# A four-layer graph network: the reset product in three rounded passes, x v in fp32, target scores by transposes, two results kept in PSUM, and another order of stages

## The chip, the cores and the metric

The kernel runs on one core of a Trainium2 chip. The metric is the device time of one execution in microseconds (us), taken as the median of several runs. The engines are called as in the profile: PE (TensorE, matmuls and transposes; PEld is its weight loading), ACT (ScalarE), DVE (VectorE), POOL (GpSimd) and SP (SyncE, which issues DMAs). Each of them works through its own list of instructions in order and waits on semaphores for the others.

## The reference

32 samples `x` of 512 nodes by 128 features, and one 512x512 adjacency matrix, go through four residual layers. After each, `x = layernorm(x + layer(x))`.

```python
# layer 0: attention over the graph
A = tanh((x @ q) @ (x @ k).T / sqrt(128) / 8) * 8
A = exp(A) * adj
out = (A / sum(A, -1)) @ x @ v
# layer 1: gated edges
x_h = elu(x @ Wi + bi)
a_src, a_tgt = x_h @ We[:H, 0], x_h @ We[H:, 0]
e = sigmoid(a_tgt[:, :, None] + a_src[:, None, :] + be) * (adj + 0.005 * (adj == 0))
recv = elu(concat[e @ x_h, x_h * sum(e, -1)] @ Wn + bn)
out = concat[recv, x_h] @ Wm + bm
# layer 2: three Chebyshev terms of the adjacency, then relu
# layer 3: five steps of a gated recurrence
m = adj @ h;  u3 = h @ u3_w.T + u3_b
z = sigmoid([m, m] @ w3_w.T + w3_b + u3)
r = sigmoid([m, m] @ w4_w.T + w4_b + u3)
hv = tanh([m, m] @ w5_w.T + w5_b + (r * h) @ u5_w.T + u5_b)
h = (1 - z) * h + z * hv
```

## The kernel before, in words

The 32 samples go through in 8 rounds of 4 slots (s = 0 to 3). A slot owns two PSUM banks, `psA[s]` and `psB[s]`, and its buffers in SBUF. Features lie on partitions in most products: `xT`, `gT` and `H` are 128x512, one column per node.

Precision is kept by splitting. A float32 tensor is copied into a rounded `fp32r` part `_hi` (by ACT), and the rest `_lo = x - hi` is formed by DVE or POOL. `three_pass` then adds up `hi hi + hi lo + lo hi` in three fp32r matmuls. Products that are not split run as one plain fp32 matmul, which shows as two records of PE in the trace.

Every engine has a hand-held list `ORDER` of stages, `name.slot`, that is repeated for each round; a `-` behind a name means that the stage belongs to the round before, so that the last steps of one round overlap with the first stages of the next. The stages that matter here, in the order in which a slot goes through them:

- `x0`, `query`, `scores01`, `scores23`, `mix` (layer 0). PE turns `x` by four transposes into `psA`, ACT and DVE split it. `stage_query` on PE makes the query product (`three_pass`) and `x v` into `psA`, which ACT copies to `xv`. ACT takes a tanh and an exponential of each of the four score tiles, `mix` multiplies them with `xv`.
- `x1`, `xh`, `gates`, `edges`, `sums1`, `agg`, `self`, `out1` (layer 1). `xh` gives `psB`; ACT makes its exponential, DVE the elu from both (`elu`). `gates` multiplies `H` with `Wn1s`, whose column 128 is the source half of `We`; ACT copies the last tile (`w_last`) and then the other three (`w`) to `xw`. PE makes the target scores as one fp32 matmul of `tgt_rows` (the target half of `We`, spread over 128 columns) with `H`. DVE forms `src_bias` from column 128. ACT takes four tanh of edges, DVE masks them, POOL adds them up.
- `x2`, `cheb01`, `cheb23`, `lap1`, `lap2` (layer 2), and `x3`, ahead of which PE runs 14 matmuls whose result is not used (`WARM`).
- for each step k = 0 to 4: `m` (adjacency product, eight passes), `uh` and `r` (into `psB`), ACT's tanh for the reset gate, DVE's `rh = (r+1) h`, `v` (candidate into `psA`, then the difference that turns `psB` into the update gate), `rh` on PE (the reset state's product with `U5`, one fp32 matmul into `psA`), ACT's tanh of `psA` into `h_new`, DVE's two instructions that give the new `H`, `t` (four transposes into `psA`), which ACT and DVE split for the next `m`. `split` on ACT and `m` on POOL split `H` itself into `xT_hi` and `xT_lo`, which `uh` reads. `v` on POOL forms `kept`, a share of the old `H`.
- `last`, `spread3`, `norm3`: the last layer norm; `spread` is DVE's statistics, `norm` ACT's four scalings, with POOL between them.

Of the kernel before, what the change touches and what calls it, by code (L numbers as in the profile page):

```python
# [23 lines left out]
F32 = mybir.dt.float32  # L24
F32R = mybir.dt.float32r
# [25 lines left out]
        r4.3- x0.0 v4.3- rh4.3- x0.1 query.0 x0.2 query.1 scores01.0 query.2 x0.3 scores01.1 scores23.0 norm3.0- scores23.1
        query.3 scores01.2 norm3.1- scores01.3 scores23.2 norm3.2- scores23.3 norm0.0 norm3.3- x1.0 norm0.1 x1.1 xh.0 norm0.2
        xh.1 x1.2 gates.0 edges.0 xh.2 gates.1 norm0.3 gates.2 x1.3 edges.1 sums1.0 xh.3 edges.2 sums1.1 self.0 gates.3 edges.3
        sums1.2 self.1 self.2 sums1.3 self.3 norm1.0 norm1.1 x2.1 norm1.2 x2.0 x2.2 norm1.3 cheb01.1 x2.3 cheb01.0 cheb01.2
# [1048 lines left out]
```

## Time and profile before

| | |
|---|---|
| time, median of 3 runs | 1966.28 us (1962.49 to 1971.65) |
| profiled execution | 1967.26 us, its span 1965.2 us, granted clock 0.982 of full |
| busy share of the span | PE 94%, PEld 73%, DVE 70%, ACT 68%, POOL 47% |
| one round, first `x0` transposes to those of the next | 238.30 us (992.9 to 1231.2, the fifth of eight) |

The span runs from the first to the last instruction, and about 2 us of an execution lie outside it. PE's ends are modelled, so that a matmul row is longer than the time PE needs for it: what PE needs is read from one row's start to the next one's start. ACT and DVE may start an instruction while the last one still drains, so that starts count there too. The rows are below.

### The profile page before, as it was taken

What the parts mean: (1) busy time and instruction counts of PE and PEld (TensorE: products, weight loads), DVE (VectorE), ACT (ScalarE), POOL (GpSimd) and SP (SyncE); (2) the same over time, 40 slices, a digit from 0 to 9 for tenths busy, and PEclk for the clock granted to TensorE, in tenths of its full rate; (3) what the DMA queues carried; (4) which work ended last, traced back from release to release, by engine and by line L of the source; (5) the groups of instructions that cost most, each with busy time, mean ns of one, the idle gap of its engine ahead of it and who ended that gap; (6) DMA issues with size and microseconds to landing.
All of it is one profiled execution on the core that took longest, in us unless ns stands there. A gap on an engine that the chain in (4) does not pass through costs nothing.

```text
span 1965.2 us, 26575 instructions
## 1 busy us (share of the span) xinstructions
PE 1839.3 (94%) x9419; PEld 1435.2 (73%) x9419; DVE 1370.4 (70%) x3054; ACT 1344.1 (68%) x2689; POOL 922.9 (47%) x1009
## 2 busy tenths in 40 slices
PE   2999999899998999889998999989999899999997
PEld 2767777777867778587785877858777677776775
DVE  6776668766687667876678666876667766677666
ACT  0756678576775768667685667856668566685666
POOL 2364445444364443744446444463443544545445
PEclk6999999999999999999999999999999999999998
DMA  2000001000010000100000000100001000000000
GB/s 71 23 1 1 1 1 44 1 1 1 6 38 1 1 1 12 33 1 1 1 17 28 1 1 0 44 1 1 1 1 44 1 1 1 1 23 1 1 1 23
DMA packets 13479, 20.94 MB, mean 11 GB/s; under 512 B 2720, under 2 KB 5024, under 8 KB 13216
## 3 DMA queue, kind: packets, MB, share of 16 engines
q1 hardware_dynamic: 10768, 18.68, 2.8%
q8 instruction: 76, 1.25, 0.3%
q10 hardware_dynamic: 2576, 0.53, 0.1%
q14 instruction: 59, 0.48, 0.1%
HBM read 10.82 MB, written 8.39 MB: 10 GB/s over the span
## 4 chain that ended last, share of the span: by engine, by line
PE 76%; DVE 12%; ACT 6%; POOL 3%; issue 2%; DMA 0%; DVEq 0%; SPq 0%; ACTq 0%; POOLq 0%
PE psA L1016 7%; PE psA L1017 7%; PE psA L1048 7%; PE psB L845 5%; PE psA L840 5%; PE psB L847 5%; PE psB L846 5%; DVE E L711 4%; PE psA L846 4%; PE psA L847 4%; PE psA L845 4%; PE psA L916 3%; PE psB L916 3%; PE psB L1042 2%; PE psB L1040 2%
## 5 line engine op out<-in xcount | busy, mean ns | idle before, releaser
L388 POOL TENSOR_TENSOR S<-S,H 128x512 f32<-128x512 f32 x160 | 210.4, 1315 | 365.0 <-ACT S L531 365.0
L383 POOL TENSOR_TENSOR xT_lo<-H,xT_hi 128x512 fp32r<-128x512 f32 x160 | 215.8, 1361 | 156.8 <-ACT xT_hi L539 109.8
L1016 PE MATMUL psA<-adjT_hi,nh_hi 128*128 128x512 f32 x640 | 266.1, 416 | 7.4 <-DVE nh_lo L637 6.7
L429 ACT ACTIVATE X<-X,shift,rstd 128x128 f32<-128x128 f32 x512 | 212.0, 508 | 65.1 <-POOL shift L359 64.7
L1017 PE MATMUL psA<-adjT_hi,nh_lo 128*128 128x512 f32 x640 | 252.7, 395 | 0.0
L794 DVE SCALAR_TENSOR_TENSOR E<-E,H 128x512 f32<-128x512 f32 x160 | 139.0, 873 | 128.5 <-ACT E L525 128.5
L354 POOL TENSOR_TENSOR neg_mean<-zero_cols,mv 128x4 f32<-128x4 f32 x128 | 43.0, 336 | 314.2 <-DVE mv L654 314.2
L529 ACT ACTIVATE E<-psB,z_bias 128x512 f32<-128x512 f32 x160 | 110.5, 691 | 81.5 <-PE psB L1042 81.5
L637 DVE TENSOR_TENSOR gT_lo<-psA,gT_hi 128x512 fp32r<-128x512 f32 x160 | 107.2, 682 | 78.1 <-ACT gT_hi L521 78.1
L1048 PE MATMUL psA<-E,u5T 128*128 128x512 f32 x320 | 161.0, 593 | 0.0
L1016 PEld LDWEIGHTS psA<-adjT_hi,nh_hi 128*128 128x128 f32 x640 | 120.3, 188 | 46.5 <-DVE nh_lo L637 17.1
L525 ACT ACTIVATE E<-psB,r_bias 128x512 f32<-128x512 f32 x160 | 109.6, 690 | 56.4 <-PE psB L847 55.0
L799 DVE SCALAR_TENSOR_TENSOR E<-E 128x512 f32<-128x512 f32 x160 | 121.1, 757 | 36.5 <-ACT E L535 36.5
L357 POOL TENSOR_TENSOR rstd<-rstd,neg_half 128x4 f32<-128x4 f32 x128 | 138.4, 1081 | 10.0
L1017 PEld LDWEIGHTS psA<-adjT_hi,nh_lo 128*128 128x128 f32 x640 | 120.4, 188 | 27.7 <-issue 3.8
L637 DVE TENSOR_TENSOR nh_lo<-psA,nh_hi 128x512 fp32r<-128x512 f32 x128 | 88.1, 688 | 70.0 <-ACT nh_hi L544 68.9
L521 ACT CAST gT_hi<-psA 128x512 fp32r<-128x512 f32 x160 | 91.5, 588 | 54.7 <-PE psA L1017 52.8
L803 DVE SCALAR_TENSOR_TENSOR H<-E,S 128x512 f32<-128x512 f32 x160 | 118.7, 742 | 5.5
L535 ACT ACTIVATE E<-psA,hv_bias 128x512 f32<-128x512 f32 x160 | 109.9, 687 | 16.9 <-PE psA L1048 16.8
L943 PE MATMUL psA<-E,U 128*128 128x512 f32 x256 | 115.1, 592 | 0.0
L647 DVE BATCH_NORM_STATS2 stat<-X 128x6 f32<-128x128 f32 x512 | 111.5, 280 | 3.8
L711 DVE SCALAR_TENSOR_TENSOR E<-E,edge_mask 128x512 f32<-128x512 f32 x128 | 103.7, 870 | 5.6 <-ACT E L474 5.6
(228 smaller groups left out, 5306.6 us busy)
## 6 DMA issues: line engine op xcount, KB each, us to landing
xin<-in_x SPq DMA_DIRECT2D x32, 256.0 KB, 3.0
out<-X SPq DMA_DIRECT2D x32, 256.0 KB, 2.0
E<-in_adj SPq DMA_DIRECT2D x1, 1024.0 KB, 6.1
E<-in_L_gnn_w_w SPq DMA_DIRECT2D x3, 128.0 KB, 6.4
E<-in_L_gnn_weight SPq DMA_DIRECT2D x1, 192.0 KB, 7.2
E<-in_L_gnn_u_w SPq DMA_DIRECT2D x2, 64.0 KB, 7.7
Wm_sb<-in_L_gnn_Wm ACTq DMA_DIRECT2D x1, 128.0 KB, 7.5
E<-in_L_gnn_q SPq DMA_DIRECT2D x1, 64.0 KB, 5.8
```

Of the source, the lines that this page charges most:

```text
L383: nc.gpsimd.tensor_tensor(xT_lo[s][:, :], H[s][:, :], xT_hi[s][:, :].bitcast(F32), ALU.subtract).then_inc(pool_done[s], 1)
L388: nc.gpsimd.tensor_tensor(kept[s], kept[s], H[s][:, :], ALU.mult).then_inc(pool_done[s], 1)
L429: last = nc.scalar.activation(X[s][:, t, :], X[s][:, t, :], ACT.Identity, scale=rstd[s][:, t:t + 1], bias=shift[s][:, t:t + 1])
L637: return nc.vector.tensor_tensor(lo, src, hi.bitcast(F32), ALU.subtract)
L711: nc.vector.scalar_tensor_tensor(out=E[s][:, t, :], in0=E[s][:, t, :], scalar=1.0, in1=edge_mask[:, t, :], op0=ALU.add, op1=ALU.mult).then ...
L794: nc.vector.scalar_tensor_tensor(out=rh[s], in0=r_gate[s], scalar=1.0, in1=H[s][:, :], op0=ALU.add, op1=ALU.mult).then_inc(vector_done[s], 1)
L845: nc.tensor.matmul(dst, w_hi, m_hi, start=start, stop=False)
L846: nc.tensor.matmul(dst, w_hi, m_lo, start=False, stop=False)
L847: return nc.tensor.matmul(dst, w_lo, m_hi, start=False, stop=stop)
L1016: nc.tensor.matmul(psA[s][:, :], hi, adjT_hi[:, m, :], start=(m == 0), stop=False)
L1017: last = nc.tensor.matmul(psA[s][:, :], lo, adjT_hi[:, m, :], start=False, stop=(exact and m == TILES - 1))
L1048: nc.tensor.matmul(psA[s][:, :], U5[:, :], rh[s], start=False, stop=True).then_inc(product[s], 1)
```

## The change

Six things change.

1. **Reset state's product.** `stage_rh` on PE becomes three fp32r passes with `U5_hi` and `U5_lo`. For them ACT copies `rh` into `xT_hi` (stage `rsplit`) and POOL subtracts into `xT_lo` (stage `rsplit`, too); the first two passes wait for ACT alone, the third for POOL.
2. **x v.** The twelve fp32r passes over 128 columns become four fp32 matmuls of `H` with `v_sb`. For them ACT copies the turned `x` from `psA` into `H`, behind its split in `x0`; DVE's `x0` waits for that copy.
3. **Target scores.** `Wn1s` gets a 130th column, the target half of `We`, so that `gates` makes these scores, too; `edges` on PE is four transposes of that column spread over 128, and waits for the second copy (`w`) where it waited for the first.
4. **src_bias** is formed by ACT, right ahead of its tanh, and no longer by DVE.
5. **PSUM.** The exponentials of both elus go to the slot's other PSUM bank, and the candidate `h_new` stays in `psA`; each was in SBUF.
6. **Order.** All four lists are new. They are also cut at another place: those of PE, ACT and DVE begin further back in the recurrence of the round before, POOL's begins behind it.

The piece of PE's list around the last reset products of a round:

```diff
-        uh4.2- r4.2- t4.0- rh4.1- m4.3- v4.2- t4.1- x0.0 rh4.2- uh4.3- r4.3- x0.1 v4.3- t4.2- rh4.3- query.0 x0.2 query.1 t4.3-
+        m4.2- uh4.2- v4.1- t4.0- t3.3- r4.2- x0.0 rh4.1- v4.2- m4.3- rh4.2- t4.1- uh4.3- r4.3- x0.1 v4.3- t4.2- query.0 x0.2
```

The candidate's place, and POOL's new stage:

```diff
-        h_new = [E[s][:, 2, :] for s in range(SLOTS)]
+        h_new = [psA[s][:, :] for s in range(SLOTS)]
...
+            def stage_rsplit(s, r, k):
+
+                pool.wait_ge(xT_hi_ready[s], XT_HIS * r + XT_HI[f"rh{k}"])
+                nc.gpsimd.tensor_tensor(xT_lo[s][:, :], rh[s], xT_hi[s][:, :].bitcast(F32), ALU.subtract).then_inc(pool_done[s], 1)
```

ACT's stages:

```diff
             def stage_x0(s, r):
                 turn(s, r, "x0")
+                nc.scalar.copy(H[s][:, :], psA[s][:, :]).then_inc(copied[s], 1)
...
-                nc.scalar.activation(U[s][:, 0:N], psB[s][:, :], ACT.Exp, bias=bi_sb[:, :]).then_inc(exp_done[s], 1)
+                nc.scalar.activation(psA[s][:, :], psB[s][:, :], ACT.Exp, bias=bi_sb[:, :]).then_inc(exp_done[s], 1)
...
             def stage_edges(s, r):
-                act.wait_ge(vector_done[s], VECTORS * r + VECTOR["src_bias"])
+                act.wait_ge(copied[s], COPIES * r + COPIED["w"])
+                nc.scalar.activation(src_bias[s][:, :].unsqueeze(2), xw[s][:, :, D:D + 1], ACT.Identity,
+                                     scale=0.5, bias=half_be[:, :]).then_inc(biased[s], 1)
+                act.wait_ge(biased[s], r + 1)
...
+            def stage_rsplit(s, r, k):
+                act.wait_ge(vector_done[s], VECTORS * r + VECTOR[f"rh{k}"])
+                nc.scalar.copy(xT_hi[s][:, :], rh[s]).then_inc(xT_hi_ready[s], 1)
```

PE's stages `query`, `edges` and `rh`:

```diff
-                    c = slice(t * P, (t + 1) * P)
-                    last = three_pass(psA[s][:, t * D:(t + 1) * D], xT_hi[s][:, c], xT_lo[s][:, c], v_hi[:, :], v_lo[:, :])
+                    last = nc.tensor.matmul(psA[s][:, t * D:(t + 1) * D], H[s][:, t * P:(t + 1) * P], v_sb[:, :],
+                                            start=True, stop=True)
...
-                pe.wait_ge(copied[s], COPIES * r + COPIED["w_last"])
-                nc.tensor.matmul(psB[s][:, :], tgt_rows[:, :], H[s][:, :], start=True, stop=True).then_inc(product[s], 1)
+                pe.wait_ge(copied[s], COPIES * r + COPIED["w"])
+                transpose_tiles(psB[s], lambda t: xw[s][:, t, D + 1:D + 2].to_broadcast([P, P])).then_inc(product[s], 1)
...
-                pe.wait_ge(vector_done[s], VECTORS * r + VECTOR[f"rh{k}"])
-                nc.tensor.matmul(psA[s][:, :], U5[:, :], rh[s], start=False, stop=True).then_inc(product[s], 1)
+                pe.wait_ge(xT_hi_ready[s], XT_HIS * r + XT_HI[f"rh{k}"])
+                nc.tensor.matmul(psA[s][:, :], U5_hi[:, :], xT_hi[s][:, :], start=False, stop=False)
+                nc.tensor.matmul(psA[s][:, :], U5_lo[:, :], xT_hi[s][:, :], start=False, stop=False)
+                pe.wait_ge(pool_done[s], POOLS * r + POOL[f"rh_lo{k}"])
+                nc.tensor.matmul(psA[s][:, :], U5_hi[:, :], xT_lo[s][:, :], start=False, stop=True).then_inc(product[s], 1)
```

The first place is PE in step 1 of the recurrence. Before, from the last pass of slot 1's `r` (`psB1`) to slot 1's product with `u5T`:

```order
L847 MATMUL psB1<-gT_hi1,Gw_lo 128x512
L1048 MATMUL psA0<-E0,u5T 128x512
L845 MATMUL psB2<-gT_hi2,Gw_hi 128x512
L846 MATMUL psB2<-gT_lo2,Gw_hi 128x512
L847 MATMUL psB2<-gT_hi2,Gw_lo 128x512
L845 MATMUL psA1<-gT_hi1,Gw_hi 128x512
L846 MATMUL psA1<-gT_lo1,Gw_hi 128x512
L847 MATMUL psA1<-gT_hi1,Gw_lo 128x512
L1040 MATMUL psB1<-gT_hi1,Gw_hi 128x512
L1041 MATMUL psB1<-gT_lo1,Gw_hi 128x512
L1042 MATMUL psB1<-gT_hi1,Gw_lo 128x512
L1048 MATMUL psA1<-E0,u5T 128x512
```

Now, from the end of slot 2's `m` to slot 0's product; slot 1's `r` lies further up, ahead of 19 more matmuls:

```order
L1033 MATMUL psA2<-adjT_hi,nh_lo1 128x512
L856 MATMUL psA3<-ident,H3 128x128 x4
L1064 MATMUL psA1<-xT_hi1,U5_hi 128x512
L1065 MATMUL psA1<-xT_hi1,U5_lo 128x512
L1067 MATMUL psA1<-xT_lo1,U5_hi 128x512
L861 MATMUL psA0<-gT_hi0,Gw_hi 128x512
L862 MATMUL psA0<-gT_lo0,Gw_hi 128x512
L863 MATMUL psA0<-gT_hi0,Gw_lo 128x512
L1056 MATMUL psB0<-gT_hi0,Gw_hi 128x512
L1057 MATMUL psB0<-gT_lo0,Gw_hi 128x512
L1058 MATMUL psB0<-gT_hi0,Gw_lo 128x512
L1064 MATMUL psA0<-xT_hi0,U5_hi 128x512
```

What was one instruction for each slot is three, and between the `r` of slot 1 and its product now stand `uh` and `r` of slot 0, `v` of slot 1, `m` of slot 2 and `t` of slot 3, where `r` of slot 2 and `v` of slot 1 stood.

The second place is ACT in layer 0 of the first round, from the first turned `x` on (in later rounds stages of step 4 stand between these). Before:

```order
L423 CAST xT_hi0<-psA0 128x512
L423 CAST xT_hi1<-psA1 128x512
L438 CAST gT_hi0<-psB0 128x512
L440 COPY xv0<-psA0 128x4x128
L423 CAST xT_hi2<-psA2 128x512
L438 CAST gT_hi1<-psB1 128x512
L440 COPY xv1<-psA1 128x4x128
L446 ACTIVATE E0<-psA0 128x512
L446 ACTIVATE E0<-psB0 128x512
L449 ACTIVATE E0<-E0 128x512 x2
L438 CAST gT_hi2<-psB2 128x512
L440 COPY xv2<-psA2 128x4x128
```

Now:

```order
L435 CAST xT_hi0<-psA0 128x512
L447 COPY H0<-psA0 128x512
L435 CAST xT_hi1<-psA1 128x512
L447 COPY H1<-psA1 128x512
L451 CAST gT_hi0<-psB0 128x512
L453 COPY xv0<-psA0 128x4x128
L435 CAST xT_hi2<-psA2 128x512
L447 COPY H2<-psA2 128x512
L451 CAST gT_hi1<-psB1 128x512
L453 COPY xv1<-psA1 128x4x128
L459 ACTIVATE E0<-psA0 128x512
L459 ACTIVATE E0<-psB0 128x512
```

A copy to `H` stands behind each split of `x`, ahead of whatever that slot or the next does.

The third place is ACT in layer 1, from the `gates` copies of slot 0 to the edges of slot 1. Before:

```order
L423 CAST xT_hi2<-psA2 128x512
L466 COPY U0<-psB0 128x129
L468 COPY U0<-psA0 128x387
L474 ACTIVATE E0<-psB0,src_bias0 128x512 x4
L462 ACTIVATE U2<-psB2,bi_sb 128x512
L466 COPY U1<-psB1 128x129
L468 COPY U1<-psA1 128x387
L429 ACTIVATE X1<-X1,shift3,rstd3 128x128 x4
L466 COPY U2<-psB2 128x129
L468 COPY U2<-psA2 128x387
L423 CAST xT_hi3<-psA3 128x512
L474 ACTIVATE E0<-psB1,src_bias1 128x512 x4
```

Now:

```order
L479 COPY U0<-psB0 128x130
L481 COPY U0<-psA0 128x390
L435 CAST xT_hi2<-psA2 128x512
L485 ACTIVATE src_bias0<-U0,half_be 128x4
L490 ACTIVATE E0<-psB0,src_bias0 128x512 x4
L479 COPY U1<-psB1 128x130
L481 COPY U1<-psA1 128x390
L441 ACTIVATE X1<-X1,shift3,rstd3 128x128 x4
L475 ACTIVATE psA2<-psB2,bi_sb 128x512
L435 CAST xT_hi3<-psA3 128x512
L485 ACTIVATE src_bias1<-U1,half_be 128x4
L490 ACTIVATE E0<-psB1,src_bias1 128x512 x4
```

Each slot's four tanh are now led by ACT's own `src_bias`, the copies of slot 0 stand ahead of the turning of slot 2's `x`, and those of slot 2 have moved behind the edges of slot 1.

## Rows read from the trace of the kernel before

**Rows 1.** Windows of round five: its four stretches, then a piece of the first.

```profile
992.90:1029.90 37.00, 37.00 (x246) 32.69 (x245) 28.97 (x85) 33.10 (x68) 14.21 (x24) 1.00 0.06 22
1029.90:1081.00 51.10, 44.28 (x215) 28.46 (x213) 42.62 (x101) 30.76 (x64) 34.47 (x37) 1.00 0.09 27
1081.00:1116.00 35.00, 32.12 (x213) 30.29 (x214) 24.48 (x74) 21.13 (x61) 11.54 (x19) 0.95 0.00 1
1116.00:1231.20 115.20, 115.11 (x506) 86.91 (x506) 71.70 (x120) 82.65 (x146) 53.41 (x46) 1.00 0.00 1
...
1010.00:1020.00 10.00, 10.00 (x68) 9.09 (x67) 5.14 (x11) 10.00 (x23) 0.00 (x0) 1.00 0.07 26
```

Its columns are the window, its length, busy us and instructions of PE, PEld, DVE, ACT and POOL, the granted clock, DMA share and GB/s.

**Rows 2.** Timeline of PE in a step: start, us, line, operation, tiles.

```profile
1138.15 1.88 PE L1048 MATMUL psA<-E,u5T 128*128 128x512 f32 x4
1139.86 0.60 PE L840 MATMUL psA<-ident,H 128*128 128x128 f32 x4
1140.22 0.48 PE L1016 MATMUL psA<-adjT_hi,nh_hi 128*128 128x512 f32 x1
...
1148.68 0.39 PE L845 MATMUL psB<-xT_hi,U_hi 128*128 128x512 f32 x1
...
1149.38 0.39 PE L845 MATMUL psB<-gT_hi,Gw_hi 128*128 128x512 f32 x1
```

**Rows 3.** Groups of instructions: busy us and mean ns, then idle time before them.

```profile
L525 ACT ACTIVATE E<-psB,r_bias 128x512 f32<-128x512 f32 x160 | 109.6, 690 | 56.4 <-PE psB L847 55.0
L794 DVE SCALAR_TENSOR_TENSOR E<-E,H 128x512 f32<-128x512 f32 x160 | 139.0, 873 | 128.5 <-ACT E L525 128.5
L539 ACT CAST xT_hi<-H 128x512 fp32r<-128x512 f32 x128 | 78.5, 619 | 15.2 <-DVE H L803 15.2
L383 POOL TENSOR_TENSOR xT_lo<-H,xT_hi 128x512 fp32r<-128x512 f32 x160 | 215.8, 1361 | 156.8 <-ACT xT_hi L539 109.8 <-ACT H L517 47.1
L388 POOL TENSOR_TENSOR S<-S,H 128x512 f32<-128x512 f32 x160 | 210.4, 1315 | 365.0 <-ACT S L531 365.0
```

**Rows 4.** Timeline of POOL and of DVE in a step.

```profile
1173.49 1.29 POOL L383 TENSOR_TENSOR xT_lo<-H,xT_hi 128x512 fp32r<-128x512 f32 x1 [1.03 <-ACT xT_hi L539]
...
1173.54 1.79 DVE L794 SCALAR_TENSOR_TENSOR E<-E,H 128x512 f32<-128x512 f32 x1
```

**Rows 5.** Timeline of PE in layer 0: x v, and the fp32 mix.

```profile
999.40 0.22 PE L845 MATMUL psA<-v_hi,xT_hi 128*128 128x128 f32 x1
...
1000.69 0.62 PE L840 MATMUL psA<-ident,xin 128*128 128x128 f32 x4
...
1023.10 1.95 PE L916 MATMUL psB<-xv,E 128*128 128x129 f32 x16
1024.81 0.48 PE L845 MATMUL psA<-gT_hi,xT_hi 128*128 128x512 f32 x1
```

**Rows 6.** Timeline of ACT in layer 0.

```profile
1008.09 0.59 ACT L423 CAST xT_hi<-psA 128x512 fp32r<-128x512 f32 x1
1008.57 0.62 ACT L446 ACTIVATE E<-psA 128x512 f32<-128x512 f32 x1
```

**Rows 7.** Chain that ended last, in layer 1: start, us, what.

```profile
1039.77 0.87 PE psB L937 x2
...
1050.62 1.16 DVE src_bias L704
...
1053.71 5.13 DVE E L711 x4
```

**Rows 8.** Timeline of ACT and DVE in layer 1, slot 0.

```profile
1039.14 0.27 ACT L466 COPY U<-psB 128x129 f32<-128x129 f32 x1 [0.30 <-PE psB L930]
...
1039.81 0.48 ACT L468 COPY U<-psA 128x387 f32<-128x387 f32 x1 [0.40 <-PE psA L932]
...
1040.33 0.28 DVE L704 TENSOR_SCALAR src_bias<-U,be_sb 128x4 f32<-128x4 f32 x1 [0.65 <-ACT U L468]
1040.73 2.42 ACT L474 ACTIVATE E<-psB,src_bias 128x512 f32<-128x512 f32 x4 [0.44 <-PE psB L937]
```

More of the change, by code:

```diff
@@ new lines @@
+        rh4.3- query.1 scores01.0 t4.3- query.2 x0.3 scores01.1 scores23.0 scores23.1 query.3 scores01.2 mix.0 scores01.3
+        scores23.2 mix.1 scores23.3 mix.2 x1.0 mix.3 x1.1 xh.0 xh.1 gates.0 x1.2 edges.0 gates.1 xh.2 x1.3 edges.1 agg.0 xh.3
+        gates.2 sums1.0 edges.2 gates.3 self.0 agg.1 sums1.1 edges.3 out1.0 agg.2 self.1 sums1.2 agg.3 self.2 out1.1 sums1.3
+        self.3 out1.2 out1.3 x2.1 x2.0 cheb01.1 x2.2 cheb01.0 cheb01.2 x2.3 cheb23.1 cheb23.0 cheb01.3 cheb23.2 cheb23.3 lap1.1
@@ L49 @@
+        rh3.0 v3.2 r3.1
     """,
     "scalar": """
[L51 to L54, printed above, removed]
@@ L62 @@
+        rh2.3 split2.2 rsplit3.0 m3.2 split2.1 v3.0 m3.1 r3.2 t2.3 rh3.0 split2.3 rsplit3.2 v3.2 r3.1 rsplit3.1 m3.3 rh3.2
+        split3.0 t3.0 v3.1 rh3.1 r3.3 m4.0 split3.2 rsplit3.3 split3.1 t3.1 r4.0 v3.3 t3.2 rsplit4.0 m4.1 rh3.3 v4.0 rh4.0
+        split3.3 r4.1
     """,
     "vector": """
[L64 to L65 removed]
@@ L66 @@
-        rh4.3- query.0 x0.2 query.1 last.3- spread3.3- query.2 x0.3 scores01.0 scores23.0 query.3 scores01.1 scores23.1 sums0.0
-        spread0.0 scores01.3 scores01.2 scores23.2 sums0.1 spread0.1 scores23.3 sums0.2 spread0.2 x1.0 sums0.3 x1.1 spread0.3
-        xh.0 xh.1 gates.0 x1.2 edges.0 xh.2 gates.1 x1.3 edges.1 gates.2 xh.3 sums1.0 edges.2 self.0 gates.3 sums1.1 edges.3
-        sums1.2 out1.0 spread1.0 self.1 self.2 sums1.3 out1.1 spread1.1 self.3 out1.2 spread1.2 out1.3 spread1.3 x2.1 x2.0 x2.2
@@ L103 @@
 XT = {"x0": 1, "x1": 2, "x2": 3}
-XT_HI = {"x0": 1, "x1": 2, "sum": 3, "x2": 4, "x3": 5, **{f"h{k}": 6 + k for k in range(STEPS - 1)}}
+XT_HI = {name: n + 1 for n, name in enumerate(
+    ["x0", "x1", "sum", "x2", "x3"] + [f"{name}{k}" for k in range(STEPS) for name in ("rh", "h")][:-1])}
 XT_HIS = len(XT_HI)
 GT = {"query": 1, **{f"m{k}": 2 + k for k in range(STEPS)}}
-COPIED = {"xv": 1, "w_last": 2, "w": 3, "x3": 4}
+COPIED = {"x0": 1, "xv": 2, "w_last": 3, "w": 4, "x3": 5}
 NH = {"x3": 1, **{f"h{k}": 2 + k for k in range(STEPS - 1)}}
@@ L191, in build @@
         S = per_slot("S", [P, 2, N])
-        U = per_slot("U", [P, TILES * DS])
-        xw = [U[s][:, :].rearrange("p (t d) -> p t d", d=DS) for s in range(SLOTS)]
+        U = per_slot("U", [P, TILES * DW])
+        xw = [U[s][:, :].rearrange("p (t d) -> p t d", d=DW) for s in range(SLOTS)]
         H = per_slot("H", [P, N])
@@ L929, in stage_gates @@
                 t = TILES - 1
-                nc.tensor.matmul(psB[s][:, 0:DS], H[s][:, t * P:(t + 1) * P], Wn1s[:, :], start=True, stop=True).then_inc(product[s], 1)
+                nc.tensor.matmul(psB[s][:, 0:DW], H[s][:, t * P:(t + 1) * P], Wn1s[:, :], start=True, stop=True).then_inc(product[s], 1)
                 for t in range(TILES - 1):
```

107 lines of the change are left out of this document (55 added, 52 removed).

## The prediction

> **What bounds the kernel now.** I read the windows of one round first, since a round repeats eight times, then starts on PE where PE is full, and the chain of work that ended last where it is not. In the recurrence (the fourth window) PE is busy for 115.11 of 115.2 us, while ACT has 82.65, DVE 71.70 and POOL 53.41 [rows 1]. PE is full in earnest there: three passes over 512 columns start 0.70 us apart in all, 0.233 us each, one right behind the other [rows 2]. So in this window a microsecond less for PE is one less of time, as long as no other engine comes late. In layer 0 (the first window) PE has 37.00 of 37.0 us, but ACT has 33.10, and 10.00 of 10.0 in the piece from 1010 on [rows 1]: two engines are full at once, and a saving on PE alone is not sure to show. In layer 1 (the second window) no engine is full, PE has 44.28 of 51.1 us [rows 1]; there the chain counts, and it runs through target scores, `src_bias` and DVE's masks [rows 7]. The third window has PE at 32.12 of 35.0 us and a granted clock of 0.95 [rows 1].
>
> **Reset product on PE.** Two fp32 products, four records, take from 1138.15 to 1139.86, 0.855 us each; three rounded passes take 0.70 us [rows 2]. The gain is 0.155 us for each of 160 products (5 steps, 32 samples), **24.8 us**, if PE waits nowhere for them.
>
> **What the rounded parts cost the other engines.** Each product adds a copy on ACT and a subtraction on POOL. The nearest rows are the split of `H`, the same sizes from the same memory: 619 ns on ACT, 1361 on POOL [rows 3]. ACT starts its next copy 0.48 us after a 0.59 us one [rows 6], so that one of 0.62 occupies it for some 0.52. About 17 of a round's 20 fall into the fourth window: ACT goes from 82.65 to 91.5 us, POOL from 53.41 to 76.5, against 112.6 left for PE (115.2 less 17 times 0.155). Neither reaches PE, and I cost both at nothing; PE is their cover, and without it ACT's part alone would be 160 times 0.52, 83 us.
>
> **The longer path to the product.** Behind the last pass of `r` come ACT's tanh 0.69, DVE's `rh` 0.87, the copy 0.62 and the subtraction 1.36 [rows 3], together 3.54 us, and some 0.4 us for hand-overs at 0.1 each (from ACT to DVE one took 0.04 [rows 8]): about 4.0 us, where it was about 1.8. Only the third pass needs all of it. What PE has to do meanwhile is in its list: at the tightest place that I find, from `r4.2` to `rh4.2`, it is four transposes 0.36 us, three, six and eight passes of 0.233, and the first two passes of the product itself, 4.8 us. In step 1, slot 1, it is twenty passes, the transposes and the first two, 5.5 us. So the third pass is covered, with 0.8 us to spare where least. Behind the waiting pass stand PE's next stages, of other slots, and ACT's tanh of the candidate.
>
> First the row that bears on this cover: DVE's `rh` took 1.79 us where a POOL instruction had begun 0.05 us before it, against 0.87 in the mean [rows 3, 4]. With that one value the path is 4.9 us, 0.1 more than the tightest cover, and nothing elsewhere; the sum stays as it is. The Trainium skill (SBUF — State Buffer, section "SBUF: two separate sides") has a rule for it: a DVE instruction with two inputs in SBUF and a POOL instruction that reads SBUF shut each other out for the whole length of the one that came first. The trace agrees in that row. By the rule the change has two faces, more POOL instructions for `rh` to run into, and one input less in SBUF for the two instructions that make the new `H`; by it alone the sum would be some 0.1 us in each round worse, 1 us.
>
> **Candidate in PSUM, exponentials in PSUM.** No row shows ACT writing there, nor DVE with a candidate from there. PE covers both in the recurrence; I take nothing, and 0.1 us either way for each of 160, 16 us, would have to be uncovered to show, of which the likeliest range takes in a part.
>
> **x v.** Twelve passes take from 999.40 to 1000.69, 1.29 us. Fp32 records over 129 columns take 1.71 us for sixteen, 0.107 each, so four products of two records take 0.86 [rows 5]. PE gains 0.43 us for each slot, 1.7 us in a round. ACT pays a copy for it, 0.48 us a slot [rows 6], 1.9 us in a round, and in the same window about three of the copies for step 4, 1.6 us. ACT's 33.10 us become 36.6; PE's 37.0 become 34.8 (less 1.7, and 0.5 for three reset products, counted above). ACT is then the fuller of the two: if the window ends with ACT packed without a gap, it gains 0.4 us, if PE sets its end, 2.2. Beyond the 0.5 already counted this is between -0.1 and 1.7 us. I take 0.7, nearer to the end that ACT sets, since ACT is without a gap from 1010 on already [rows 1]: **5.6 us** in eight rounds.
>
> **Layer 1.** In slot 2 the chain holds 1.16 us of DVE's `src_bias` [rows 7], which alone, in slot 0, takes 0.28 [rows 8]. On ACT it is some 0.27 by the small copy to `xw` [rows 8], so 0.9 us leave the chain. The target scores take 0.87 us there [rows 7], four transposes 0.36 [rows 2], but they now wait for the second copy, which ends at 1040.29, against 1039.41 for the first [rows 8]: in slot 0 the transposes would end at about 1040.9 with their drain, and the tanh started at 1040.73 [rows 8], 0.2 us lost. In the other slots ACT is held by the slot before, and the wait is hidden. That ACT's copies of slot 0 now stand ahead of the turning of slot 2's `x` gives the chain another 0.5 us (one copy's 0.48 [rows 6]). Together 1.2 us a round, **9.6 us**. The ends: 0.9 us lost, if the second copy is waited for in full and the rest hidden; 2.6 won, if 0.5 us of scores count in two slots, and 1.16 and 0.48 in full. DVE's masks of 5.13 us behind [rows 7] stay as they are.
>
> **The rest.** Ahead of the first and behind the last round nothing covers: one copy to `H` 0.48, and one copy and one subtraction less 0.155 us, **2.3 us** lost. `gates` with one column more, and the set-up, are nothing.
>
> The sum is 24.8 + 5.6 + 9.6 - 2.3 = 37.7 us. The profiled execution takes 1967.26 us, a span of 1965.2 and 2.1 us around it, 1.0 above the median of the runs; from there it is 1929.6, and against the median 1928.6. I say **1928 us**.
>
> **The rivals.**
>
> - *ACT sets layer 0, and keeps its gaps.* ACT's 3.9 us of gaps in the first window stay as waits for PE and DVE, and the 3.5 us come on top: 40.5 us instead of 37.0, 28 us in eight rounds. Then 20.8 us of the reset product, 9.6 of layer 1, less 28 and 2.3, leave nothing: 1966 us. For it: ACT is the fullest next to PE, and DVE's `x0` waits for the copy. Against it: the gaps lie ahead of 1010, where the list can fill them. Chance 0.08.
> - *POOL comes late for the third pass*, and the kernel is slower. POOL's list has three instructions of 1.3 us for each slot and step, and if one of the others, or a blocked `rh`, stands ahead of the subtraction, the path is 5.3 to 6.3 us against covers of 4.8 to 5.5. If that befalls one product in four, 40 times 1.3, it costs 52 us: 1980 us. It decides from 0.24 us a product in the mean, 37.7 over 160. For it: the shared waits [rows 4]; against it: POOL has a third of the fourth window left. Chance 0.09.
> - *Layer 1 gets longer.* The second copy is waited for and the rest is hidden, 0.9 us lost a round instead of 1.2 won: 1945 us. Chance 0.15.
> - *Layer 1 and the clock give more.* The chain gives 2.6 us a round, and the third window, whose clock of 0.95 costs 1.75 of its 35.0 us [rows 1], runs at full clock since PE no longer idles ahead of it: 11 and 14 us more, 1903 us. Chance 0.18.
>
> **How the numbers follow.** My forecast has 0.50, and its own range is 1909 (13.6 for x v and 2.6 a round in layer 1) to 1948 (no gain from x v, half of layer 1's, 10 us of short waits in the recurrence). The likeliest time is 1928. Two runs of this kernel differ by up to 9 us, so 0.5%, 10 us, is about what can be told from no change. Faster by more than that: 0.50, 0.15 and 0.18, 0.83. Within it 0.08, slower 0.09. The range goes down to 1898, a little past the fourth rival, and up to 1957, past the third, and leaves out the other two.
>
> **What would show it.** In the changed trace three passes of the reset product start within 0.70 us, PE stays at 115 of 115 in the recurrence, which is about 3 us a round shorter, and no wait of PE on POOL's `xT_lo` is among the long ones. `x v` takes 0.86 us, ACT's gaps in layer 0 are gone, and that window is 36 to 36.5 us. `src_bias` is no piece of the chain. It is wrong if PE waits for POOL in the steps, or if layer 0 is longer than 37 us.

## The result, and the profile after

The changed kernel takes **1901.83 us** in the median of 4 runs (1901.73 to 1901.96), beside 1965.89 us for the kernel before on the same chip (1962.49 to 1971.65): a ratio of 0.9667, 95% interval 0.9647 to 0.9687, 64.1 us less. The forecast was 1928 us, 38 us less. The sign and the range (1898 to 1957 us) held, but the time lies outside the forecast's own part of it, 1909 to 1948, at the end that the fourth rival (1903) gave it. The sum was short by 26 us, and the experiments show that its terms were further off than their sum.

The page of the changed kernel, busy time by engine and then groups of instructions (busy us and mean ns of one, then idle time before them):

```profile
PE 1785.6 (94%) x9515; PEld 1444.5 (76%) x9515; DVE 1334.3 (70%) x3022; ACT 1442.9 (76%) x2913; POOL 1104.3 (58%) x1169
...
L394 POOL TENSOR_TENSOR xT_lo<-E,xT_hi 128x512 fp32r<-128x512 f32 x160 | 206.7, 1292 | 189.1 <-ACT xT_hi L551 189.1
...
L399 POOL TENSOR_TENSOR S<-S,H 128x512 f32<-128x512 f32 x160 | 211.7, 1325 | 65.8 <-ACT S L547 65.0
...
L810 DVE SCALAR_TENSOR_TENSOR E<-E,H 128x512 f32<-128x512 f32 x160 | 134.0, 846 | 74.0 <-ACT E L541 73.7
...
L815 DVE SCALAR_TENSOR_TENSOR psA<-E,psA 128x512 f32<-128x512 f32 x160 | 110.2, 689 | 46.4 <-ACT psA L555 46.4
...
L819 DVE SCALAR_TENSOR_TENSOR H<-psA,S 128x512 f32<-128x512 f32 x160 | 110.7, 692 | 10.7 <-POOL S L399 6.3
```

POOL's share has risen from 47% to 58% and ACT's from 68% to 76%, by L394, the new subtraction, and by the new copies. PE has kept its 94%, of a span of 1900.2 us.

Windows of round five, with columns as in [rows 1]. First before, cut at PE's first transposes for layer 2, at those for the recurrence, at the last transposes of step 4, and at the next round's layer 1 (layer 1 itself is the second row of [rows 1], 51.10 us):

```profile
1081.00:1113.80 32.80, 30.72 (x207) 29.21 (x207) 23.01 (x71) 19.03 (x57) 11.23 (x18) 0.95 0.00 1
1113.80:1241.50 127.70, 126.81 (x575) 96.45 (x576) 82.96 (x149) 92.29 (x162) 61.27 (x59) 1.00 0.00 1
1241.50:1268.20 26.70, 26.70 (x184) 24.24 (x182) 19.16 (x58) 25.55 (x55) 6.60 (x12) 1.00 0.08 30
```

Then the changed kernel in the same cuts: layer 1, layer 2, recurrence, layer 0, and last the layer 1 of the round before, where the clock dips:

```profile
996.00:1044.30 48.30, 42.39 (x222) 28.83 (x220) 40.00 (x95) 31.71 (x68) 34.32 (x35) 1.00 0.09 28
1044.30:1075.80 31.50, 29.97 (x207) 27.62 (x206) 23.76 (x71) 18.78 (x56) 11.59 (x20) 1.00 0.00 1
1075.80:1201.00 125.20, 124.32 (x596) 100.69 (x596) 80.96 (x150) 104.73 (x188) 85.41 (x80) 1.00 0.00 1
1201.00:1225.70 24.70, 24.37 (x168) 22.17 (x165) 18.94 (x58) 24.70 (x54) 5.31 (x11) 1.00 0.09 33
764.70:814.50 49.80, 43.98 (x222) 29.33 (x220) 38.95 (x95) 31.71 (x68) 33.84 (x35) 0.97 0.08 27
```

Round five is 8.6 us shorter: 2.8 in layer 1, 1.3 in layer 2, 2.5 and 2.0 in the two windows that hold recurrence and layer 0. (Between these two the cut lies at the first of the four transposes before and at the last of them in the changed kernel, 0.3 us later; cut alike at the first, the two differences are 2.8 and 1.8.) Four of the eight rounds of the changed kernel have 49.8 us in layer 1 at a clock of 0.97; with those, the mean is 8.0 us a round, 64 in eight. PE is still full in the recurrence (124.32 of 125.2), with ACT 12 us a round busier and POOL 24.

PE's timeline of a product in the changed kernel, answering to [rows 2], and of x v, answering to [rows 5]:

```profile
978.28 1.05 PE L907 MATMUL psA<-v_sb,H 128*128 128x128 f32 x8
979.09 0.47 PE L861 MATMUL psA<-gT_hi,xT_hi 128*128 128x512 f32 x1
...
1140.83 0.39 PE L1064 MATMUL psA<-xT_hi,U_hi 128*128 128x512 f32 x1
1141.06 0.39 PE L1065 MATMUL psA<-xT_hi,U_lo 128*128 128x512 f32 x1
1141.30 0.39 PE L1067 MATMUL psA<-xT_lo,U_hi 128*128 128x512 f32 x1
1141.53 0.60 PE L856 MATMUL psA<-ident,H 128*128 128x128 f32 x4
```

Three passes take 0.70 us from start to start, as forecast, and x v takes 0.81 here and 0.89 in every second slot, 0.85 in the mean (forecast 0.86, before 1.29). What PE waits for in the changed kernel (us in total, times, longest):

```profile
PE psA L856 <- ACT X L441: 20.9, 8, 2.6
...
PE psA L861 <- DVE xT_lo L658: 11.6, 16, 1.0
...
PE psA L1032 <- DVE nh_lo L658: 6.3, 8, 0.8
...
PE psA L1067 <- POOL xT_lo L394: 0.6, 1, 0.6
```

For POOL's `xT_lo`, which the third pass needs, PE waits once in 160 products, for 0.6 us. In layer 1 the chain of the changed kernel, answering to [rows 7], holds `src_bias` on ACT with 0.20 us where DVE's had 1.16, and ACT's tanh of the edges in full where DVE's masks stood:

```profile
1004.91 0.48 ACT U L481
1005.39 0.54 ACT xT_hi L435
1005.93 0.20 ACT src_bias L485
...
1006.19 2.42 ACT E L490 x4
```

### The profile page after: what moved, and what is told of

Read it like the earlier page. It is cut to its first block, busy times and chain, and to the rows that moved or that the text cites. A ratio compares the mean times of both kernels' runs of the same rounds, so it can differ in the third digit from the quotient of the medians.

```text
span 1900.2 us, 26991 instructions
## 1 busy us (share of the span) xinstructions
PE 1785.6 (94%) x9515; PEld 1444.5 (76%) x9515; DVE 1334.3 (70%) x3022; ACT 1442.9 (76%) x2913; POOL 1104.3 (58%) x1169
## 4 chain that ended last, share of the span: by engine, by line
PE 77%; ACT 15%; DVE 6%; issue 1%; POOL 1%; DMA 0%; SPq 0%; ACTq 0%; DVEq 0%; POOLq 0%
PE psA L1032 8%; PE psA L1033 7%; PE psA L856 5%; PE psB L861 5%; PE psB L863 5%; PE psB L862 5%; PE psA L959 5%; ACT X L441 4%; PE psA L861 3%; PE psA L863 3%; PE psA L862 3%; ACT E L462 2%; ACT E L459 2%; ACT E L490 2%; PE psA L1067 2%; PE psB L1056 2%
## 5 line engine op out<-in xcount | busy, mean ns | idle before, releaser
L394 POOL TENSOR_TENSOR xT_lo<-E,xT_hi 128x512 fp32r<-128x512 f32 x160 | 206.7, 1292 | 189.1 <-ACT xT_hi L551 189.1
L1032 PE MATMUL psA<-adjT_hi,nh_hi 128*128 128x512 f32 x640 | 256.0, 400 | 7.0 <-DVE nh_lo L658 6.3
L399 POOL TENSOR_TENSOR S<-S,H 128x512 f32<-128x512 f32 x160 | 211.7, 1325 | 65.8 <-ACT S L547 65.0
L389 POOL TENSOR_TENSOR xT_lo<-H,xT_hi 128x512 fp32r<-128x512 f32 x160 | 209.6, 1314 | 54.6 <-ACT xT_hi L559 32.2
L360 POOL TENSOR_TENSOR neg_mean<-zero_cols,mv 128x4 f32<-128x4 f32 x128 | 33.9, 265 | 294.5 <-DVE mv L674 293.6
L815 DVE SCALAR_TENSOR_TENSOR psA<-E,psA 128x512 f32<-128x512 f32 x160 | 110.2, 689 | 46.4 <-ACT psA L555 46.4
L363 POOL TENSOR_TENSOR rstd<-rstd,neg_half 128x4 f32<-128x4 f32 x128 | 132.7, 1037 | 10.0
L959 PE MATMUL psA<-E,U 128*128 128x512 f32 x256 | 121.3, 619 | 0.0
L819 DVE SCALAR_TENSOR_TENSOR H<-psA,S 128x512 f32<-128x512 f32 x160 | 110.7, 692 | 10.7 <-POOL S L399 6.3
L551 ACT CAST xT_hi<-E 128x512 fp32r<-128x512 f32 x160 | 99.0, 624 | 22.7 <-DVE E L810 22.4
L555 ACT ACTIVATE psA<-psA,hv_bias 128x512 f32<-128x512 f32 x160 | 105.8, 661 | 11.7 <-PE psA L1067 8.5
```

The source lines that it names most:

```text
L389: nc.gpsimd.tensor_tensor(xT_lo[s][:, :], H[s][:, :], xT_hi[s][:, :].bitcast(F32), ALU.subtract).then_inc(pool_done[s], 1)
L394: nc.gpsimd.tensor_tensor(xT_lo[s][:, :], rh[s], xT_hi[s][:, :].bitcast(F32), ALU.subtract).then_inc(pool_done[s], 1)
L399: nc.gpsimd.tensor_tensor(kept[s], kept[s], H[s][:, :], ALU.mult).then_inc(pool_done[s], 1)
L959: nc.tensor.matmul(psA[s][:, :], xw[s][:, t, 0:D], E[s][:, t, :], start=(t == 0), stop=False)
L1032: nc.tensor.matmul(psA[s][:, :], hi, adjT_hi[:, m, :], start=(m == 0), stop=False)
```

## The experiments

Each is compared with the kernel before on its own chip, whose median was 1965.1 to 1965.9 us. "Against the changed kernel" is against its 1901.8 us. Mean lengths of a round's parts are read from the same cuts as the windows, over seven rounds of a trace.

### One part undone at a time

**e1: the reset product in one fp32 pass**, without its copies on ACT and subtractions on POOL; order and the rest as changed.

```diff
-                pe.wait_ge(xT_hi_ready[s], XT_HIS * r + XT_HI[f"rh{k}"])
-                nc.tensor.matmul(psA[s][:, :], U5_hi[:, :], xT_hi[s][:, :], start=False, stop=False)
...
+                pe.wait_ge(vector_done[s], VECTORS * r + VECTOR[f"rh{k}"])
+                nc.tensor.matmul(psA[s][:, :], U5[:, :], rh[s], start=False, stop=True).then_inc(product[s], 1)
```

> The changed kernel with the reset product again as one fp32 matmul, without its copy on ACT and its subtraction on POOL; all else, the order too, as changed. The sum of the prediction has 160 products of 0.155 us, 24.8 us, wholly on the path: 1927 us (theory A, each edit is worth its own time on PE). If the extra work on ACT and POOL costs something elsewhere, undoing it gives part back: 1920 us or less. If the order was made for this edit and falls apart without it: above 1932 us.

Measured: 1926.18 us, ratio 0.9798 (0.9781 to 0.9814), 24.4 us against the changed kernel. This is theory A. The term of 24.8 us holds, in a kernel that has the candidate in PSUM.

**e2: x v in twelve rounded passes**, without ACT's copy.

```diff
-                    last = nc.tensor.matmul(psA[s][:, t * D:(t + 1) * D], H[s][:, t * P:(t + 1) * P], v_sb[:, :],
-                                            start=True, stop=True)
+                    c = slice(t * P, (t + 1) * P)
+                    last = three_pass(psA[s][:, t * D:(t + 1) * D], xT_hi[s][:, c], xT_lo[s][:, c], v_hi[:, :], v_lo[:, :])
```

> The changed kernel with x v again as twelve rounded passes, without ACT's copy of the turned x. Theory A (PE sets layer 0, so that the whole 0.43 us of each of 32 slots counts): 13.8 us more, 1915.6 us. The prediction's term (ACT sets layer 0): 5.6 us more, 1907.4 us. Theory B (what went beyond the prediction comes from the order of stages): between none and 5.6 us more.

Measured: 1916.14 us, ratio 0.9743 (0.9727 to 0.9759), 14.3 us against the changed kernel. In the mean the recurrence window is 0.9 us longer and layer 0 0.7; this is layer 0 of a round of e2:

```profile
1213.40:1238.79 25.39, 25.22 (x176) 22.98 (x174) 18.56 (x56) 24.71 (x53) 5.36 (x11) 1.00 0.09 32
```

PE has 25.22 of 25.39 us here, where the changed kernel has 24.37 of 24.70. PE's full saving, 0.43 us x 32 slots or 13.8 us, shows in the time (theory A), so PE set the end. ACT, with 24.70 of 24.70 us busy in that window of the changed kernel and one copy more for each slot, took nothing of it back.

**e3: target scores as an fp32 matmul and `src_bias` on DVE; e5: the scores alone; e6: `src_bias` alone.** In e3 and e6 a stage `gates` stands ahead of `edges` in DVE's list.

```diff
-                transpose_tiles(psB[s], lambda t: xw[s][:, t, D + 1:D + 2].to_broadcast([P, P])).then_inc(product[s], 1)
+                nc.tensor.matmul(psB[s][:, :], tgt_rows[:, :], H[s][:, :], start=True, stop=True).then_inc(product[s], 1)
...
-                nc.scalar.activation(src_bias[s][:, :].unsqueeze(2), xw[s][:, :, D:D + 1], ACT.Identity,
-                                     scale=0.5, bias=half_be[:, :]).then_inc(biased[s], 1)
...
+                nc.vector.tensor_scalar(src_bias[s][:, :].unsqueeze(2), xw[s][:, :, D:D + 1], be_sb[:, :], 0.5,
+                                        ALU.add, ALU.mult).then_inc(vector_done[s], 1)
```

> The changed kernel with the target scores again as one fp32 matmul that waits for the first copy alone, and src_bias again on DVE, right ahead of its edges. Layer 1 is 2.4 us a round shorter in the changed kernel. Theory A (these two edits made it so): 19 us more, 1921 us. The prediction's term: 9.6 us more, 1911.4 us. Theory B (the order made layer 1 shorter): under 5 us more, 1902 to 1907 us.

> The changed kernel with the target scores alone again as one fp32 matmul that waits for the first copy; src_bias stays on ACT. Undone together with src_bias it cost 30.5 us. Theory C (the fp32 matmul's extra 0.5 us stand in layer 1's chain for each of four slots): 16 us more, 1918 us. Theory D (nearly all of the 30.5 us is src_bias on DVE, which runs into POOL; the scores' wait for the second copy takes back what the transposes give): 0 to 5 us more, 1902 to 1907 us.

> The changed kernel with src_bias alone again on DVE, ahead of each slot's edges; the scores stay transposes. Theory C: the rest of the 30.5 us, some 14, 1916 us. Theory D: 25 to 30 us more, 1927 to 1932 us, with DVE's src_bias at over 1 us in the mean.

Measured: e3 1932.37 us (ratio 0.9829, 0.9812 to 0.9845), e5 1913.82 (0.9739, 0.9723 to 0.9756), e6 1932.69 (0.9829, 0.9812 to 0.9845): 30.5, 12.0 and 30.9 us against the changed kernel. The two don't add up: with `src_bias` on DVE the scores are hidden behind it. No theory holds whole: e3 costs more than any of them said, e5 lies between C and D, and e6 has D's time without D's row (over 1 us). What ACT waits for in e6:

```profile
ACT E L487 <- DVE src_bias L722: 65.6, 32, 3.7
```

One wait for each slot, 2.05 us in the mean, up to 3.7. The instruction itself takes 556 ns in the mean there, 314 on ACT in the changed kernel. So what DVE's `src_bias` costs is mostly its place in DVE's queue, not its own length: ACT, which needs it next, stands idle until DVE has come to it.

A part of the three times goes with the clock. Cut at the same transposes, layer 1 has a granted clock of 0.94 to 0.97 in all eight rounds of e6, six of e3 and seven of e5, against four of the changed kernel. In the rounds at 1.00 it takes 51.52 us in e3 and 49.03 in e5 where the changed kernel has 48.3, so that some 26 of e3's 30.5 us and 6 of e5's 12.0 are there at full clock.

**e7: candidate and both exponentials in SBUF; e13: the candidate alone.** e13 is the first pair of lines.

```diff
-        h_new = [psA[s][:, :] for s in range(SLOTS)]
+        h_new = [E[s][:, 2, :] for s in range(SLOTS)]
...
-                nc.scalar.activation(psA[s][:, :], psB[s][:, :], ACT.Exp, bias=bi_sb[:, :]).then_inc(exp_done[s], 1)
+                nc.scalar.activation(U[s][:, 0:N], psB[s][:, :], ACT.Exp, bias=bi_sb[:, :]).then_inc(exp_done[s], 1)
```

> The changed kernel with the candidate and both exponentials again in SBUF. The prediction costs this at nothing: 1902 us. Theory E: the order alone made the recurrence 3 us a round longer with the instructions of before, and of the undone edits the reset product and x v leave just this unexplained; DVE's two instructions for the new H then have two inputs in SBUF and are held up by POOL, which is busier than before: 24 us more, 1926 us, with those two above 0.75 us in the mean and 3 us a round more from x3 to the next x1.

> The changed kernel with the candidate alone back in SBUF (the two exponentials of layer 1 and 2 stay in PSUM). If the candidate's two DVE instructions of each of 160 steps carry the 96 us: 1985 to 1998, since the exponentials come 8 times less often a round than the candidates. If the exponentials' part in layers 1 and 2 is a third: about 1965. If it is the exponentials: under 1930.

Measured: e7 **1997.96 us**, ratio 1.0173 (1.0156 to 1.019), and e13 1995.82 us, ratio 1.0151 (1.0134 to 1.0168): 96.1 and 94.0 us against the changed kernel, and slower than before. The edit that was costed at nothing is the largest of all, and the candidate carries nearly all of it. Theory E had the cause and a quarter of the size. DVE's three instructions of a step in e7:

```profile
L819 DVE SCALAR_TENSOR_TENSOR H<-E,S 128x512 f32<-128x512 f32 x160 | 195.5, 1222 | 5.5
L815 DVE SCALAR_TENSOR_TENSOR E<-E 128x512 f32<-128x512 f32 x160 | 162.2, 1014 | 46.4 <-ACT E L555 46.4
L810 DVE SCALAR_TENSOR_TENSOR E<-E,H 128x512 f32<-128x512 f32 x160 | 138.7, 875 | 62.2 <-ACT E L541 61.4
```

The two that have the candidate among their operands take 1222 and 1014 ns, where the changed kernel has 692 and 689 for the same work. The timelines of e7 show where it goes, first DVE's, then POOL's:

```profile
1149.17 1.15 DVE L815 SCALAR_TENSOR_TENSOR E<-E 128x512 f32<-128x512 f32 x1
1150.36 1.64 DVE L819 SCALAR_TENSOR_TENSOR H<-E,S 128x512 f32<-128x512 f32 x1
...
1155.93 0.69 DVE L819 SCALAR_TENSOR_TENSOR H<-E,S 128x512 f32<-128x512 f32 x1
...
1149.73 1.71 POOL L399 TENSOR_TENSOR S<-S,H 128x512 f32<-128x512 f32 x1
```

L815 runs from 1149.17 to 1150.32; POOL's L399 begins inside it, takes 1.71 us in place of some 1.3 and ends at 1151.44; L819 begins at 1150.36, inside L399, and ends at 1152.00, 0.56 us behind it. At 1155.93, with no POOL instruction running, L819 takes 0.69 us. The same places in the changed kernel:

```profile
1139.89 0.69 DVE L819 SCALAR_TENSOR_TENSOR H<-psA,S 128x512 f32<-128x512 f32 x1 [0.20 <-POOL S L399]
...
1145.49 0.69 DVE L815 SCALAR_TENSOR_TENSOR psA<-E,psA 128x512 f32<-128x512 f32 x1 [1.42 <-ACT psA L555]
1146.38 0.69 DVE L819 SCALAR_TENSOR_TENSOR H<-psA,S 128x512 f32<-128x512 f32 x1 [0.20 <-POOL S L399]
...
1139.75 1.29 POOL L394 TENSOR_TENSOR xT_lo<-E,xT_hi 128x512 fp32r<-128x512 f32 x1
...
1144.99 2.53 POOL L399 TENSOR_TENSOR S<-S,H 128x512 f32<-128x512 f32 x2 [0.19 <-ACT S L547]
```

Here DVE's instructions start and end inside POOL's, and take 0.69 us all the same. Over a whole trace: of the 160 last products of a step (L819) in e7, the 95 that start while a POOL instruction of about 1 us or longer has 0.1 us or more to go take 1583 ns in the mean, the other 65 take 695. In the changed kernel the 97 and the 63 both take 692. So away from POOL the candidate's place makes no difference to this product, 695 or 692 ns. Before, in SBUF too, only 16 of 160 met POOL so.

What PE waits for in e7, and two recurrence windows of e7 in the cuts used above:

```profile
PE psA L856 <- DVE H L819: 19.9, 25, 2.2
PE psA L1032 <- DVE nh_lo L658: 19.5, 16, 1.7
...
PE psB L861 <- DVE gT_lo L658: 15.8, 16, 1.5
...
PE psA L1067 <- POOL xT_lo L394: 0.6, 1, 0.6
```

```profile
884.20:1018.90 134.70, 127.70 (x596) 99.74 (x596) 98.50 (x150) 104.77 (x188) 95.21 (x79) 1.00 0.00 1
1126.40:1263.70 137.30, 130.30 (x596) 101.80 (x596) 98.49 (x150) 104.79 (x188) 95.14 (x79) 0.98 0.00 1
```

At full clock the recurrence is 134.7 us in place of 125.2, 9.5 us a round or 76 in eight, in some rounds 2.6 more at a clock of 0.98. Over seven rounds its mean is 10.8 us longer, 87 in eight, with two of the seven at full clock, and layer 1 is 1.1 longer, also at a lower clock in most rounds: together nearly the 96.1. PE waits for DVE's results, and hardly ever for POOL's.

### Is it POOL's new work, or the new order?

**e12: e1 and e7 together**, SBUF as before and no copies and subtractions for the reset product. **e4: the kernel before with the new order alone**, the four tables of `ORDER` replaced (names of stages that it has not are left out, `gates` stands ahead of `edges` on DVE). **e8: the kernel before, in its own order, with target scores and `src_bias` as changed.**

> The changed kernel with two parts undone together: the reset product in one fp32 pass (so the GRU's reset state is not rounded to a high and a low part, which takes 20 copies of ACT and 20 subtractions of POOL out of a round), and candidate and exponentials in SBUF. Theory E (the SBUF operands cost 96 us because POOL, busier by the low parts of the reset state, holds up the DVE's instructions that read and write SBUF alone): with POOL relieved the SBUF form costs much less, 10 to 40 us over the 1926.2 us of the kernel with the reset product alone undone, so 1936 to 1966, and DVE's last product of a step (H<-E,S) falls from 1222 ns to under 950. Rival F (the SBUF form costs DVE and ACT the same whatever POOL does): 1926.2 + 96 = 2022, with H<-E,S still at about 1200 ns.

> The kernel before, all its instructions as they were, in the changed kernel's order of stages (the new stages left out, DVE's src_bias ahead of each slot's edges). Theory A: the order alone is worth nothing, 1961 to 1971 us. Theory B: it is worth what the prediction missed, some 27 us, 1939 us. If the order is only good together with the edits: above 1971 us.

> The kernel before, in its own order, with the target scores by transposes and src_bias on ACT, nothing else changed. If these two edits are worth in any order what they are in the new one (30.5 us): 1935 us. The prediction's term: 9.6 us, 1956 us. If they need the new order, since the old one has the slots' stages elsewhere: 1960 us or more.

Measured: e12 1956.33 us, ratio 0.9952 (0.9936 to 0.9969); e4 1997.87 us, ratio 1.0165 (1.0145 to 1.0185); e8 1971.16 us, ratio 1.003 (1.0017 to 1.0043). DVE's last product of a step in e12:

```profile
L816 DVE SCALAR_TENSOR_TENSOR H<-E,S 128x512 f32<-128x512 f32 x160 | 174.7, 1092 | 5.5
```

e12 is 30.1 us slower than e1, so without the three passes, that is without POOL's subtractions and ACT's copies for them, candidate and exponentials in SBUF cost 30 us, not 96. Theory E holds in its time (10 to 40 us) and misses in its row: 1092 ns, not under 950. 64 of 160 still start beside a POOL instruction, and those take 1689 ns. The same 1091 ns stand in the trace of e4, which has nothing new but the order, where 742 stood before. So both count: the new order puts this product beside POOL's work in 64 cases where it was 16, and with POOL's subtractions it is 95. From e12 to e7 DVE's other two products of a step grow as well, the one ahead of it from 883 to 1014 ns and `rh` from 768 to 875.

By the windows of e4, cut at the same transposes and over seven rounds, the order alone makes the recurrence 4.1 us a round longer and layer 1 1.9, and layers 2 and 0 1.0 shorter each.

With these a ladder can be made, each step a kernel that ran:

| kernel | us | step |
|---|---|---|
| before | 1965.5 | |
| e4: new order | 1997.9 | +32.4 |
| e12: and x v in fp32, scores by transposes, `src_bias` on ACT | 1956.3 | -41.6 |
| e1: and candidate and exponentials in PSUM | 1926.2 | -30.1 |
| changed: and the reset product in three passes | 1901.8 | -24.4 |

The third row agrees with e2 and e3 (14.3 and 30.5, 44.8 in all). Taken in another order the last two steps look unlike: from e12 to e7 the three passes *cost* 41.6 us, and only then does PSUM give 96.1.

e8 says the same of layer 1. In the old order its two edits lose 5.6 us, where they are worth 30.5 in the new one. Its trace shows the clock at work: layer 1 takes 50.71 us in the one round at 1.00 (51.10 before) and 52.76 in the seven others, at 0.94. Ahead of the fall PE waits 2.1 us for ACT's second copy (`w`), which the transposes of the scores now need. What the two edits are worth in the old order at full clock, with idle matmuls in that wait, was not tried.

### The clock

**e10: the kernel before with 8 matmuls whose result nothing reads, ahead of slot 1's transposes for layer 2. e11: the changed kernel with 8 such ahead of slot 3's transposes for layer 1.**

```diff
-WARM = {"x3": [(0, 0, 0, 14)]}
+WARM = {"x3": [(0, 0, 0, 14)], "x1": [(3, 0, 0, 8)]}
...
             def stage_x1(s, r):
+                keep_warm("x1", s)
```

> The kernel before with 8 more matmuls whose result nothing reads, ahead of the transposes of slot 1 for layer 2, where TensorE waits for ScalarE. Theory G (layer 2 is 1.0 us a round longer before than after because the granted clock falls there to 0.95): the clock stays at 1.00 through layer 2, which goes from 32.5 to about 31.5 us, 8 us in 8 rounds: 1957 against 1965. Rival H (layer 2's own instructions got shorter or its inputs came earlier): no change, 1965, or longer by what the 8 matmuls take where TensorE doesn't wait, up to 3.1 us a round: 1965 to 1990.

> The changed kernel with 8 more matmuls whose result nothing reads, ahead of the transposes of slot 3 for layer 1, where TensorE waits 2.6 to 3.0 us for ScalarE's X. Layer 1 takes 48.3 us in rounds at granted clock 1.00 and 49.8 in rounds at 0.97, which alternate. If the wait lets the clock fall: all rounds take 48.3, 4 x 1.5 = 6 us less, 1896. If the fall comes from another place, or the matmuls outlast the wait: 1902 to 1910.

Measured: e10 1969.29 us, ratio 1.0015 (1.0005 to 1.0025); e11 **1896.15 us** (1895.87 to 1896.43), ratio 0.9645 (0.9629 to 0.9661), the fastest of all. Layers 1 and 2 of a round of e10, then the layer 1 of e11:

```profile
794.14:846.51 52.37, 45.96 (x223) 29.93 (x221) 43.67 (x105) 30.76 (x64) 35.68 (x39) 1.00 0.08 26
846.51:878.03 31.52, 29.32 (x207) 27.56 (x206) 21.94 (x66) 18.78 (x57) 10.05 (x17) 1.00 0.00 1
```

```profile
992.95:1041.32 48.37, 44.30 (x230) 30.33 (x229) 40.01 (x95) 31.73 (x68) 34.41 (x35) 1.00 0.09 28
```

In e10 layer 2 goes from 32.80 us at 0.95 to 31.52 at 1.00, as Theory G said, but the matmuls make the window ahead of it 52.37 us, where 51.10 stood: it is given back on the spot, and the kernel is not faster. So Theory G had the clock right and the total wrong. In e11 the matmuls lie in PE's longest wait of layer 1, the one of 2.6 us on ACT's `X`, and 0.8 us are left of it; layer 1 takes 48.33 to 48.38 us in all eight rounds, where four took 49.8 at a mean clock of 0.97, a small part of the window at 1.2 GHz and the rest at 2.4. The 5.7 us are what those four rounds cost (they don't alternate strictly, as the expectation has it). The wait of 2.6 us stands in all eight rounds of the changed kernel; in the four it is followed within 1.4 us of its end by the fall to 1.2 GHz.

## Why the prediction was right, and where its steps were wrong

**Reset product, right on its size and wrong on its condition.** 24.8 us forecast, 24.4 measured. PE set the recurrence before and after, as the fourth row of [rows 1] said, and POOL's part came in time (one wait of 0.6 us). But the claim that ACT's and POOL's new work costs nothing held only because of another edit: with the candidate in SBUF the same passes lose 41.6 us (e12 to e7).

**"Candidate in PSUM, exponentials in PSUM ... I take nothing", the step that failed.** It was worth 96.1 us beside the passes, 30.1 without them. The prediction had the row: `rh` at 1.79 us beside a POOL instruction [rows 4]. It also wrote down that two instructions of a step lose an input in SBUF. What it did not do is count how often the two would meet under the new order and with 160 more POOL instructions. It priced one meeting for `rh`, 0.1 us a round, and held the other two for covered. By the Trainium skill (SBUF — State Buffer, section "SBUF: two separate sides") a DVE instruction with two inputs in SBUF and a POOL instruction that reads SBUF lock each other out for the whole of the one that starts first. The rows of e7 agree, 1583 ns beside POOL and 695 otherwise, and so do those of the changed kernel, where one input of each is in PSUM and both cases take 692. The rival "POOL comes late for the third pass" (1980 us) had the right engine and the wrong victim: in e7 PE waits for DVE, hardly for POOL.

**x v, mis-sized: 5.6 us forecast, 14.3 measured.** PE's gain a slot was right, 0.43 us. The failing step is "nearer to the end that ACT sets, since ACT is without a gap from 1010 on". Being full in the profile did not make ACT the bound: the end that PE sets (2.2 us a round with the 0.5 of the reset products) was the true one. (The 0.48 us that price ACT's copy are read from a copy that a tanh follows [rows 6], not a copy; nothing hangs on it.)

**Layer 1, mis-sized: 9.6 us forecast.** Its window goes from 51.10 us to 48.30 or 49.80, 2.1 us less in the mean of these in place of 1.2, within the ends given. Undoing the two edits costs 30.5 us in the new order, where making them in the old one loses 5.6; in both a part is the clock's. `src_bias` was priced by its length in the chain, 1.16 us in slot 2 [rows 7]; e6 shows the price in the new order to be ACT's wait, 2.05 us in each slot, and the clock that falls with it.

**The order, not a term at all.** Alone it loses 32.4 us. The sum gave it 0.5 us a round in layer 1 and nothing elsewhere. Besides 1.0 us a round each in layers 2 and 0, its worth is that the other edits can use it: it brings DVE's work next to POOL's, which PSUM makes harmless, and ACT's next to DVE's, which `src_bias` on ACT makes harmless.

**The clock, a rival.** "Layer 1 and the clock give more", 1903 us at a chance of 0.18, was near in the total. Layer 2 runs at 1.00 in place of 0.95 and is 1.3 us shorter in round five, 1.0 in the mean, 8 us in all. e4 has it at 31.57 us and at 1.00 already, so that it comes with the order.

**The sum.** 24.8 + 5.6 + 9.6 - 2.3 reads 37.7; the windows of round five give 4.5 us for recurrence and layer 0, 2.8 for layer 1 and 1.3 for layer 2, less half of a 1.5 us dip: 7.9 a round, 63 in eight, of the 64.1 measured. By the windows the sum was short by some 8 us in layer 1, 8 in layer 2, and 7 in recurrence and layer 0; the 2.3 us of "The rest" were not measured by themselves. That it came so near is in part luck: on the ladder the order (+32.4) and PSUM (-30.1), neither a term of the sum, nearly cancel.

**The signs.** The three passes, the full PE and the shorter recurrence came as named. `src_bias` is still a piece of the chain, of 0.20 us. And a sign of being wrong came true: from the first `x0` transposes to layer 1 the changed kernel takes 39.9 us, more than 37. It does not tell what it was meant to, since the new list puts `x0.0` ahead of `rh4.1`, `v4.2` and `m4.3` and so more of the recurrence into that window.

What was not tried is all edits but the order in the old order. Why the clock falls in layer 1 in only four of the eight rounds of the changed kernel stays open.

## What to carry to other kernels

Before an engine is given more work "in the shade" of another, look through the trace for instructions of its neighbours that ran longer beside it, and count how often they would run side by side in the new order; a single long row among short ones of the same kind (1.79 us against 0.69) shows what a meeting can cost. Moving one operand of such a pair to PSUM can be the edit that makes all the others pay, though it shortens nothing by itself. Undo parts one at a time from the changed kernel and build them up from the old one: where the two disagree (24 us gained or 42 lost for the same three passes) the parts depend on each other, and an order that is good with one set of parts can be slower with another.
